# Moving one mix and a few weight units in an eight-core FFN and long-convolution kernel

**Profile.** The page is one execution under the profiler, slowest core; times in us unless marked ns, Lnnn a source line. Parts: engine busy times, 40 slices in busy tenths (PEclk is TensorE's granted clock), DMA queues, the critical chain, the costliest instruction groups (busy, mean ns, idle before and its releaser), DMA issues.

```text
span 256.3 us, 9364 instructions; the slowest of 8 cores (250.3 to 256.3 us)
## 1 busy us (share of the span) xinstructions
PE 225.0 (88%) x4138; PEld 184.0 (72%) x4138; DVE 165.9 (65%) x380; ACT 95.6 (37%) x219; POOL 45.3 (18%) x63
## 2 busy tenths in 40 slices
PE   0957479889996898877899999999999999999994
PEld 0943475777984898877896575838478888888884
DVE  3774987879989869893938963565745894222202
ACT  2626358395545384444131047340347201022000
POOL 1004800141221222020000003300007910007000
PEclk9999855999998699997779999999999999999999
DMA  6999999999622220123777663263100001001011
GB/s 111 293 321 311 324 253 312 324 291 296 179 64 79 81 73 3 31 70 95 195 207 202 211 217 132 76 189 93 64 3 3 3 3 45 3 0 43 0 41 42
DMA packets 19014, 33.83 MB, mean 132 GB/s; under 512 B 1917, under 2 KB 14477, under 8 KB 18845
## 3 DMA queue, kind: packets, MB, share of 16 engines
q1 hardware_dynamic: 12245, 24.49, 31.6%
q10 hardware_dynamic: 6728, 8.74, 12.2%
HBM read 31.06 MB, written 2.17 MB: 130 GB/s over the span
## 4 chain that ended last, share of the span: by engine, by line
PE 62%; DVE 16%; DMA 6%; DVEq 6%; issue 4%; ACT 1%; ACTq 1%; SPq 1%; POOL 0%; POOLq 0%
PE ps L757 20%; PE ps L914 17%; PE ps L879 13%; DMA xin<-in_x 6%; PE ps L844 5%; DVE ps L1010 4%; PE ps L790 3%; DVE onehot L992 3%; DVEq L1009 2%; PE ps L890 2%; DVE x1t L1237 1%; DVE y_sb L1275 1%; PE ps L801 1%; DVE front L952 1%; DVE ht L1174 1%
## 5 line engine op out<-in xcount | busy, mean ns | idle before, releaser
L757 PEld LDWEIGHTS ps<-bd,onehot 128*128 128x128 fp8e4 x3072 | 82.3, 97 | 19.9 <-issue 15.0
L757 PE MATMUL ps<-bd,onehot 128*128 128x36 bf16 x3072 | 85.6, 181 | 10.9 <-ACT w L593 4.2
L1010 DVE COPY_PREDICATED ps<-hi_words,ps 128x384 f32<-128x384 uint8 (+1 forms) x132 | 50.9, 388 | 31.7 <-PE ps L757 24.4
L593 ACT ACTIVATE w<-ps 128x96 f32<-128x96 f32 (+1 forms) x88 | 17.0, 246 | 105.9 <-DVE ps L1010 104.5
L914 PE MATMUL ps<-xc,w_hi 128*128 128x512 f32 (+1 forms) x144 | 42.6, 373 | 0.0
L844 PE MATMUL ps<-ht,q_t 128*128 128x256 f32 x256 | 37.4, 305 | 2.3 <-issue 1.2
L844 PEld LDWEIGHTS ps<-ht,q_t 128*128 128x128 f32 x256 | 34.8, 210 | 3.7 <-issue 2.2
L879 PE MATMUL ps<-strips,x1m 128*32 128x512 f32 (+3 forms) x336 | 32.4, 487 | 0.2 <-issue 0.2
L453 POOL TENSOR_TENSOR w_lo<-w,w_hi 128x1024 fp32r<-128x1024 f32 x8 | 19.3, 2434 | 68.9 <-ACT w_hi L619 68.9
L914 PEld LDWEIGHTS ps<-xc,w_hi 128*128 128x128 f32 x144 | 26.1, 189 | 4.4 <-issue 0.2
L914 PE MATMUL ps<-xc,w_lo 128*128 128x512 f32 (+1 forms) x72 | 26.3, 366 | 0.0
(11 more groups left out here) (127 smaller groups left out, 199.3 us busy)
## 6 DMA issues: line engine op xcount, KB each, us to landing
strips<-kpad SPq DMA_DIRECT2D x14, 352.0 KB
xin<-in_x SPq DMA_DIRECT2D x8, 512.0 KB, 15.2
w<-in_x SPq DMA_DIRECT2D x8, 512.0 KB, 12.8
q_raw<-in_q SPq DMA_DIRECT2D x4, 768.0 KB, 17.4
strips<-kpad SPq DMA_DIRECT2D x14, 160.0 KB
lo_direct<-in_lo ACTq DMA_DIRECT2D x2, 960.0 KB, 11.8
lo_words<-in_lo_top ACTq DMA_DIRECT2D x8, 192.0 KB
hi_words<-in_hi ACTq DMA_DIRECT2D x8, 144.0 KB
```

The costliest lines, as they stand in the source:

```text
L593: last = a.activation(w1[:, l, t:t + 2, s], view[:, :, :, leaf], ACT.Copy)
L757: last = mm(ps[:, 4 + 2 * u + i, k * GO * LW:(k + 1) * GO * LW], onehot[c % 2][:, k, t + i, :], bd[c % 2][:, part, k, :], start=(part == 0 ...
L1010: last = v.copy_predicated(view[:, :, :, 0:w], masks[:, l].unsqueeze(3).to_broadcast([P, 2, k, w]), view[:, :, :, w:2 * w])
```

**Timings so far.**

| | before |
|---|---|
| median of 3 runs | 257.92 us (257.19 to 258.8) |
| the profiled execution: time, span of its slowest core | 258.11 us, 256.3 us |
| TensorE busy (products) | 225.0 us, 88% |
| VectorE busy | 165.9 us, 65% |
| ScalarE busy | 95.6 us, 37% |
| all table-lookup products (3072) | 85.6 us |
| chain that ended last | PE 62%, DVE 16%, DMA 6%, DVEq 6%, issue 4% |
| granted clock around 35 to 45 us, and around 122 to 141 us | about 0.5, about 0.7 of full speed |
| DMA moved between 32 and 51 us | 253 to 324 GB/s |

**Task.**

```python
# x: (32, 64, 1024)
x = x + FFN0(einsum('bct,bcd->bdt', x, W0[token0]))        # 6-bit weights, scale, zero point, bias
u = x * (t < length)                                       # length per batch row
y = irfft(rfft(u) * rfft(K(log_dt, C, A)))[..., :1024]     # causal long convolution, K per channel
y = (y + u * D) * (t < length)
y = where(norm(y) > 64, y @ lut8[codes8].T, y @ lut4[codes4].T) + bias
x = x + y
```

**Modification.** Quad 1 is mixed behind turn 0, ahead of unit 6, and turned ahead of unit 7; ScalarE and VectorE handle its parts in a matching order. The counts behind tiles 12 to 15 become 2, 3, 2, 2 from 1, 5, 1, 2, with the same sum.

```diff
-UNITS_UP_TO_TILES = (2, 4, 1, 1, 0)
-UNITS_AFTER_TILE = (0, 0, 1, 0, 2, 1, 0, 1, 0, 2, 0, 2, 1, 5, 1, 2)
+UNITS_UP_TO_TILES = (2, 4, 0, 1, 1)
+UNITS_AFTER_TILE = (0, 0, 1, 0, 2, 1, 0, 1, 0, 2, 0, 2, 2, 3, 2, 2)
@@ ScalarE
             store(4)
             load_hi(2)
             convert(0)
+            store(5)
+            rows_of_h(1)
             next_part(1, 2)
             act.drain()
-            store(5)
             convert(1)
-            rows_of_h(1)
+            high_of_h(1)
             store(6)
-            high_of_h(1)
             store(7)
             sums_of_h(0)
@@ VectorE
             unit(6)
             matches(2, range(LOW))
             dve.drain()
+            low_of_h(1)
             unit(7)
-            low_of_h(1)
             spread(2)
```

**Outcome.** New time over old: 1.0134, so slower.

| | before | after |
|---|---|---|
| median | 258.36 us (4 runs, 257.19 to 266.57) | 261.72 us (4 runs, 259.86 to 266.55) |
| ratio after / before | | 1.0134, 95% interval 1.0078 to 1.019 |
| the profiled execution: time, span of its slowest core | 258.11 us, 256.3 us (core 3) | 263.06 us, 261.2 us (core 4) |

The change made the kernel slower. Timed a second time, later and in ten runs, it gave 1.0031 (0.9993 to 1.0068); the two values put the loss at 1.3% and at 0.3%, the second with an interval that just reaches no loss, where 0.5% of gain was forecast. Ratios leave out executions in which one half of the chip was disturbed, so they need not equal the quotient of the medians.

What follows compares the result with a forecast made beforehand. It took waits among TensorE, VectorE and ScalarE to bound the front, and VectorE, then TensorE to the end, behind the last tiles. 257.9 - 0.3 (front) - 0.9 (tail) = 256.7 us, range 254.9 to 259.0.

Steps and rivals of the forecast that it cites:

- they have time to spare: Tail: the kernel-tap correction comes one unit of picks (1.34 us) later and delays the strips by as much, without harm.
- Front: quad 1 has landed, or lands within 0.8 us, and is mixed in TensorE's gap: Front, TensorE's 1.40 us idle from 36.05: quad 1 landed by about 36.9, so mixing there waits up to 0.8 us.
- Front: 0.3 us of gain at tile 0, which arrives: Front, tile 0's sum: VectorE at about 52.0 against 52.70; 0.3 us taken as gain, which should arrive.
- Tail: 0.9 us less waiting for stores: Units behind tile 13: waits of 0.79 and 0.53 us for picks and stores shrink to about 0.4, giving 0.9 us.
- the pauses inside units that no engine released: Tail: a pause of 1.82 us inside a unit, unrelated to the counts, should stay or move.
- The strongest way to the other side: Front: quad 1 lands later, TensorE idles 2 us before mixing, the tail gives nothing back: about 259.3 us; no chance given.
- The clock: Around front and tail: the granted clock, low there, may shift by a microsecond or two either way.

**Why the prediction was wrong.**

**The main cause.** The strips are the matrices of the long convolution. SyncE loads them from DRAM once VectorE's tap correction, one instruction of 0.16 us, is done and the corrected kernels have been stored. The new counts put a second unit of picks ahead of that correction, so the strips are asked for later, while TensorE comes to the convolution some 5 us earlier, counted from the start of tile 12. It then waits on all eight cores for strip 3 (5.3 us on average, 2.4 to 9.6), and some of the first 32 products run at the lower clock (5.8 us for the 32 instead of 3.4). Moving the correction ahead of both units of picks, with everything else of the change in place, took the ratio to the kernel before from 1.0134 and 1.0031 (the change timed twice) to 0.9915 (0.9872 to 0.9958), and no core waited for a strip. With the correction between the two units the ratio was 0.998 (0.9927 to 1.0033), seven cores did not wait and one waited 0.46 us. The same move in the kernel before gave 1.002 (0.9985 to 1.0055), and the new counts with the old front 1.008 (1.0056 to 1.0105), with a wait on all eight cores.

**The step that failed** was one sentence: that the correction comes one unit of picks later, delays the strips by as much, "but they have time to spare".
- The lateness of the correction was right: 1.34 us forecast, 1.2 us measured (counted from tile 12's start).
- The delay of the strips was not as much but double. The stores of the kernels, which must land before a strip is read, took 1.3 us longer; a 16 KB instruction load fell among them on every core.
- There was no time to spare. I had seen that TensorE waited for no strip before, and took that for slack without measuring it. Strip 3 had landed only 2.0 to 4.8 us ahead of its use, 3.1 us on average, and 2.5 us of delay takes most of that even if TensorE comes no earlier. With the new front and the old counts, two cores waited 2.4 and 2.7 us for it.
- TensorE did come earlier, by my own sum and by far more. A gain ahead of a load's use shortens that load's slack by as much; I booked the gain on one side and the delay on the other, and did not set them against the same landing.

**Front: quad 1 has landed, or lands within 0.8 us, and is mixed in TensorE's gap.** Right. On the slowest core the mix stood right behind turn 0, at 35.13 us, and waited for no load; on four of the others it waited 0.5 to 0.9 us.

**Front: 0.3 us of gain at tile 0, which arrives.** The size came out by luck, and the arrival not at all. The sum compared 52.0 us, when VectorE would be through with its own work, with 52.70 us, when tile 0's sum began. But in the kernel before VectorE was through at 51.3 us and then idle for 1.41 us until GpSimd had made its input, so by that sum VectorE came later, not earlier. (Its terms also add up to 47.7 us where it says 47.9.) With the new front GpSimd's input came earlier: VectorE waited 0.62 us for it on most cores instead of 1.4. With the front alone tile 0's sum began 0.2 to 0.35 us earlier than in kernels with the old front, and tile 12 at 102.0 us against 101.7 and 102.1 us; the time was 1.0018 of before (0.9976 to 1.0059). I had reasoned that VectorE fills the stage. But ahead of quad 2's high half ScalarE has to see the four-bit tables stored in DRAM, which landed at 68.2 us with the new front and at 67.9 and 68.0 us with the old one, and it came to that high half at 70.8 us with either (means of the cores).

**Tail: 0.9 us less waiting for stores.** Mis-sized. From tile 12 to the convolution TensorE waited 1.31 us for stores before and 1.05 us after (means of the cores), 0.3 us less. What made the tail faster was something else. From the start of tile 12 to TensorE's readiness for the convolution it took 31.2 us before and 26.3 us after: the pauses inside units that no engine released, which I had expected to stay or move, went from 3.4 us to none, and the products took 25.2 us instead of 27.1, without the stretch at a clock of 0.77.

**The strongest way to the other side** was named in the wrong place: a late quad 1, and 259.3 us. The time came out on that side, but by another load.

**The clock** may shift by a microsecond or two, I wrote, and had that near either of the two places that are touched. It cost 2.3 us in the convolution's first 32 products on average (5.8 us against 3.4), which a forecast without a wait there could not have.

The Trainium skill's page "TensorE: Matmul & The Clock Gate" (section "What's actually happening") has TensorE's clock at two levels, 1.2 and 2.4 GHz, set by how busy the engine has been. The trace agrees: the convolution's 512-column product took 1.06 us behind the wait and 0.59 us later, and the granted clock was 0.59 on average in the idle stretch.

**What to carry to other kernels.**

Where moving work makes an engine reach a stage earlier, list what that stage waits for, and for each load measure the distance from its landing to its use before; that distance, less the time that the engine gains, less what the change adds ahead of the load's request, has to stay above zero. A load's request may hang on one short instruction (0.16 us here) which stands behind long work in its engine's order for no reason of data: put such instructions first. "It did not wait before" is not slack.

**What the runs showed of the hardware.**

The 512 packets of 128 bytes that store the corrected kernels took 1.7 to 1.8 us from the first to the last without an instruction load among them, and 2.0 to 2.7 us with one (the load itself 0.9 to 1.5 us). The last store's landing was told 0.34 to 0.35 us behind the last packet without a load, and 0.9 to 1.1 us behind it with one; together that is the 1.3 us. No run moves the load by itself, so this is what goes together on 24 cores of three executions, and no more. In the kernel before with the early correction, where the load began from 1.0 us ahead of the first packet to 0.3 us behind it, the packets took 2.1 to 2.8 us. The Trainium skill's page "Runtime: NRT & Kernel Launch" (section "Instruction fetch mechanics") says that an engine's instructions are brought in by its sequencer's own DMA queue in blocks of 16 KiB; the trace agrees, with 32 packets and 0.52 MB on queue 8, of the kind "instruction". The page "DMA: Bandwidth & Descriptors" of the Trainium skill (section "Queues, rings and completion order") adds that a DMA engine takes turns between the queues that have work for it, packet by packet; that fits a 128-byte packet standing behind one of 16 KB, though no run here isolates it.

TensorE takes longer for the same work of the tail where the strips are asked for earlier: 26.1 to 26.3 us from tile 12 to readiness where the strips started 13.4 to 13.5 us behind tile 12 (the new counts, correction behind both units), 29.2 us where they started 11.0 us behind it (the whole change with the correction between the two units of picks), 29.1 and 31.2 us with the new front alone and in the kernel before, also at 11.0 us, 32.4 us in the kernel before with the early correction, at 10.5 us, and 32.0 us with the whole change and the correction ahead of both units, at 9.8 us. Pauses inside units that no engine released make up most of it: 0.0 to 0.1 us on average in the three executions at 13.4 to 13.5 us, 2.1 to 4.4 us in the five others. The chain of the kernel with the correction between the two units, at a unit in the midst of the strips' traffic (slowest core), shows where part of it goes:

```profile
120.51 2.44 PE ps L757 x97
122.95 2.28 issue
125.23 1.57 PE ps L757 x47
```

A unit stops for 2.28 us and no engine releases it, as one did for 1.82 us in the kernel before, behind tile 13. What ends these pauses can be read from the DMA packets. Between tile 12 and the convolution the eight executions, each on eight cores, have 62 such pauses of more than 0.5 us, and every one ends 1.2 to 1.8 us behind the end of a 16 KB instruction load. Such moments make up 11% of that time, and most of the 362 loads in it have no pause behind them. So TensorE was most likely waiting for instructions in the pauses. Why those loads came late where the strips were asked for earlier is not shown; the loads themselves took 0.9 to 1.4 us, and one 2.2 us. The tail's longer way with earlier strips also means that the best place of the strips is a balance, and that the run with the correction ahead of both units, which was the fastest, need not be the best there is.
